# First setup pass of a graph-attention kernel: one chunk ahead of the first step, the other seven inside the first block

### What is the reference?

```python
Xw  = einsum('hnd,hde->hne', Xh, W)                # "values"
f1  = einsum('hnd,hd->hn', Xw, V[:, 0, :, 0])      # varies along i (query)
f2  = einsum('hnd,hd->hn', Xw, V[:, 1, :, 0])      # varies along j (neighbour)
sig = sigmoid(f1[:, :, None] + f2[:, None, :])
att = masked_softmax(adj * sig, adj != 0)
Xc  = (att @ Xw) of all heads, side by side
emb = mlp_block(batchnorm(Xc))
out = mlp_block(elu((att @ emb) @ W.T))
x   = layernorm(x + out)
x   = layernorm(x + x@w0 + (adj@x)@w1 + (adj@adj@x)@w2 + (adj@adj@adj@x)@w3)
```

### What was edited?

Ahead of the first step only chunk 0 goes through setup: its head products with two more columns (w times v2, halved) so that f2 comes out beside the values. The f1 of the first 2048 queries of pair 0 is made as a product of a 64x128 matrix of equal columns with x, which leaves f1 on all 128 partitions of PSUM; ScalarE reads the first step's f1 from there, and VectorE copies it to `f1_rows`. The other 28 value tiles and the f1 chunks for DRAM are made behind each step of the first block, whose loops are unrolled on every engine. The mask loads are issued right after the first x loads. The head matrices come as full diagonal blocks, with no memset ahead. Cut to its core:

```diff
 # sync
-            with sp.Fori(0, CHUNKS // 2) as i:
-                for c in range(2):
-                    sp.wait_ge(set_mm[c], i + START)
-                    sp.dma_start(cin[:, c], xT_view[:, :, ds((2 * i + c) * CHUNK, CHUNK)]).then_inc(set_in[c], 16)
...
+            sp.dma_start(v_sb[:], v12).then_inc(wv_in, 16)
+            sp.dma_start(wT_sb[:], head_wT).then_inc(wv_in, 16)
+            sp.dma_start(cin[:, 0], xT_view[:, :, 0:CHUNK]).then_inc(set_in[0], 16)
+            sp.dma_start(w_aug[:, :, 0:P], head_w).then_inc(w_in, 16)
+            for k in range(1, QUARTERS):
+                sp.dma_start(x_half[:, k - 1], xT[0:P, k * CHUNK:(k + 1) * CHUNK]).then_inc(x_half_in, 16)
...
 # sync, read_adjacency, at the end of step t (after the spill)
+                    if b == 0 and t == 0 and j:
+                        store_f1(j)
+                    if b == 0 and t == 3:
+                        if j == 0:
+                            store_f1(0)
+                        if j + 2 < CHUNKS:
+                            load_columns(j + 2)
...
 # tensor
+            def value_tile(tile, at, slot):
+                t = tile % CT
+                for q in range(PAIRS):
+                    mm = pe.matmul(at[:, q * WCOLS:(q + 1) * WCOLS], cin[:, slot, q, t * P:(t + 1) * P], w_aug[:, q, :],
+                                   start=True, stop=True)
+                return mm
+            def wide_f1(hh, acc):
+                a = slice(D * hh, D * (hh + 1))
+                for k in range(QUARTERS):
+                    if k:
+                        pe.wait_ge(x_half_in, 16 * (QUARTERS - 1))
+                    mm = pe.matmul(acc[:, k * BANK:(k + 1) * BANK], wv_wide[a, :],
+                                   x_half[a, k - 1] if k else cin[a, 0, 0], start=True, stop=True,
+                                   tile_position=(D * hh, 0))
+                mm.then_inc(f1_wide, 1)
+            def chunk_f1(ch):
+                c = ch % 2
+                pe.wait_ge(set_in[c], 16 * (ch // 2 + 1))
+                if ch:
+                    pe.wait_ge(f1_staged[1 - c], (ch - 1) // 2 + 1)
+                for q in range(PAIRS):
+                    mm = pe.matmul(psB[:, 2 * BANK:3 * BANK], wv_cols[:, q, :], cin[:, c, q, :],
+                                   start=q == 0, stop=q == PAIRS - 1)
+                mm.then_inc(f1_mm, 1)
+            def ahead(j, t):
+                if j == 0 and t == 0:
+                    pe.wait_ge(wv_cols_ready, 1)
+                    chunk_f1(0)
+                ch = j + 1
+                if ch < CHUNKS:
+                    if t == 1:
+                        chunk_f1(ch)
+                    pe.wait_ge(set_in[ch % 2], 16 * (ch // 2 + 1))
+                    tile = ch * CT + t
+                    pe.wait_ge(values_ready, tile - 3)
+                    value_tile(tile, psB[:, 3 * BANK:4 * BANK], ch % 2).then_inc(values_mm, 1)
...
+            for t in range(CT):
+                mm = value_tile(t, psB[:, t * BANK:(t + 1) * BANK], 0)
+            mm.then_inc(values_mm, 1)
+            wide_f1(0, psA)
+            pe.wait_ge(values_ready, 1)
+            wide_f1(1, psB)
...
+                        for j in range(ITERS):
+                            for t in range(STEPS):
+                                end = t == STEPS - 1
+                                step(j, t, 0, acc, j == 0 and t == 0, j == ITERS - 1 and end)
+                                ahead(j, t)
 # scalar
+            for j in range(ITERS):
+                for t in range(STEPS):
+                    if j == 0 and t == 1:
+                        act.wait_ge(started, 1)
+                    scores(0, 0, j, t)
+                    if j == ITERS - 1 and t == 1:
+                        for c in range(2):
+                            act.wait_ge(values_mm, NT - 3)
+                            act.wait_ge(f1_stored[c], 16 * CHUNKS // 2)
+                        load_f1(1)
 # scalar, scores
+                    if initial and j == 0 and t == 0:
+                        act.wait_ge(f1_wide, hh + 1)
+                        f1 = (psA, psB)[hh][:, :]
+                    elif initial and j == 0 and t == 1:
+                        act.wait_ge(f1_copied, hh + 1)
 # vector
+            def keep_values(tiles, src):
+                src = src.rearrange("p t (q e) -> p t q e", q=PAIRS)
+                dve.tensor_copy(values[:, tiles].rearrange("p t (q e) -> p t q e", q=PAIRS), src[:, :, :, 0:P])
+                dve.tensor_copy(f2_half[:, tiles].rearrange("p t (q h) -> p t q h", q=PAIRS), src[:, :, :, P:WCOLS]
+                                ).then_inc(values_ready, 1)
+            def kept_values(tile):
+                dve.wait_ge(values_mm, tile - 2)
+                keep_values(slice(tile, tile + 1), psB[:, 3 * BANK:3 * BANK + PAIRS * WCOLS].unsqueeze(1))
+            def stage_f1(ch):
+                c = ch % 2
+                dve.wait_ge(f1_mm, ch + 1)
+                if ch >= 2:
+                    dve.wait_ge(f1_stored[c], 16 * (ch // 2))
+                dve.tensor_copy(f1_stage[:, c], psB[:, 2 * BANK:3 * BANK]).then_inc(f1_staged[c], 1)
+            def behind(j, t):
+                tile = (j + 1) * CT + t - 1
+                if tile >= CT and tile < NT:
+                    kept_values(tile)
+                if j == 0 and t == 1:
+                    stage_f1(0)
+                if t == 2 and j + 1 < CHUNKS:
+                    stage_f1(j + 1)
...
+                    for hh in range(2):
+                        dve.wait_ge(tanh_done[0], hh + 1)
+                        dve.tensor_copy(f1_rows[:, 0, hh], (psA, psB)[hh][:, :]).then_inc(f1_copied, 1)
+                    for j in range(ITERS):
+                        for t in range(STEPS):
+                            first(0, j, t, last=j == ITERS - 1)
+                            behind(j, t)
```

More of the change, by code:

```diff
@@ L44 @@
 START = 1
-SETUP_LOADS = 16 * 6
+WCOLS = P + 2
 QUARTERS = SPAN // BANK
@@ L50, with gnn_kernel @@
 PARAMS = ["enc_g", "enc_b", "enc_mlp_b", "enc_mlp_g", "enc_mlp_beta", "dec_mlp_b", "dec_mlp_g", "dec_mlp_beta"]
-def gnn_kernel(nc, xT, adjT, head_w, head_wT, v1, v2_row, params, enc_wT, dec_wT, hop_w, out):
+def gnn_kernel(nc, xT, adjT, head_w, head_wT, v12, params, enc_wT, dec_wT, hop_w, out):
     f1_dram = nc.dram_tensor("f1_scratch", [H, N], F32, kind="Internal").ap()
@@ L80, in gnn_kernel @@
     const = placer(base)
-    w_sb = const("w_sb", [P, PAIRS, P])
+    w_aug = const("w_aug", [P, PAIRS, WCOLS])
     wT_sb = const("wT_sb", [P, PAIRS, P])
-    v_sb = const("v_sb", [P, PAIRS])
-    wv = const("wv", [P, PAIRS])
+    v_sb = const("v_sb", [P, PAIRS, 2])
+    wv = const("wv", [P, PAIRS, 2])
+    wv_wide = const("wv_wide", [P, P])
     wv_cols = const("wv_cols", [P, PAIRS, P])
@@ L89, in gnn_kernel @@
     ident = const("ident", [P, P])
-    ones = const("ones", [P, 32])
+    ones = const("ones", [P, P])
     minus_half = const("minus_half", [P, CT])
@@ L117, in gnn_kernel @@
     lhs = att("lhs", [P, STEPS, P])
-    v2_b = att("v2_b", [P, F])
     mid = placer(region + 4 * (PAIRS * N + NT * F + 2 * SPAN))
     cin = mid("cin", [P, 2, PAIRS, CHUNK])
+    x_half = mid("x_half", [P, QUARTERS - 1, CHUNK])
     ring_at = region + 4 * (PAIRS * N + NT * F + 2 * PAIRS * SPAN)
@@ L129, in gnn_kernel @@
     f1_stage = early("f1_stage", [P, 2, CHUNK])
-    prod = early("prod", [P, 2, CT, F])
     hop = placer(region)
@@ L157, in slots @@
             return [sem(f"{name}{i}") for i in range(n)]
-        weights_zeroed = sem("weights_zeroed")
         started = sem("started")
         weights_in = sem("weights_in")
+        w_in = sem("w_in")
         consts_set = sem("consts_set")
@@ L165, in gnn_kernel @@
         ident_set = sem("ident_set")
+        wv_in = sem("wv_in")
         wv_mm = sem("wv_mm")
         wv_ready = sem("wv_ready")
+        wv_cols_ready = sem("wv_cols_ready")
         set_in = slots("set_in")
-        set_mm = slots("set_mm")
-        f1_mm = slots("f1_mm")
-        set_copied = slots("set_copied")
+        x_half_in = sem("x_half_in")
+        f1_wide = sem("f1_wide")
+        f1_copied = sem("f1_copied")
+        f1_mm = sem("f1_mm")
         f1_staged = slots("f1_staged")
         f1_stored = slots("f1_stored")
-        f2_prod = slots("f2_prod")
-        f2_sum = slots("f2_sum")
-        f2_ready = sem("f2_ready")
+        values_mm = sem("values_mm")
+        values_ready = sem("values_ready")
         f1_in = slots("f1_in")
@@ L242, in gnn_kernel @@
         out_free = sem("out_free")
-        reused = [set_mm, set_copied, f1_staged, f1_stored, f2_sum, contracted, adj8_out, spilled,
+        reused = [contracted, adj8_out, spilled,
                   hop_evac, cast_done, hop_contracted]
@@ L266, in load_adj, with load_columns, store_f1 @@
                              ).then_inc(adj_in[t % STEPS], 16)
[L268 to L276, removed]
-            with sp.Fori(0, CHUNKS // 2) as i:
-                for c in range(2):
```

(133 more changed lines are left out.)

### What did one profiled run look like?

The page is one execution under the profiler, slowest core; times in us unless marked ns, Lnnn a source line. Parts: engine busy times, 40 slices in busy tenths (PEclk is TensorE's granted clock), DMA queues, the critical chain, the costliest instruction groups (busy, mean ns, idle before and its releaser), DMA issues.

```text
span 2451.1 us, 28405 instructions
## 1 busy us (share of the span) xinstructions
PE 2122.0 (87%) x9996; PEld 1075.7 (44%) x9996; DVE 1321.4 (54%) x1222; ACT 1901.9 (78%) x1014; POOL 32.0 (1%) x41
## 2 busy tenths in 40 slices
PE   5777787778778877779899999979999999999997
PEld 3222222222222222243333333334688888888886
DVE  5877786679878766676766676663111111112221
ACT  4899999999999999659999999744555555555553
POOL 0000000000000000000000000001000000000000
PEclk8999999999999999899999999989999999999999
DMA  4999844478996444238989888613333333333332
GB/s 159 355 324 325 295 192 192 179 270 314 338 328 235 194 179 191 112 151 319 353 303 348 302 333 313 229 52 137 129 90 90 90 92 96 90 87 99 106 111 86
DMA packets 182026, 501.64 MB, mean 205 GB/s; under 512 B 11456, under 2 KB 122176, under 8 KB 154208
## 3 DMA queue, kind: packets, MB, share of 16 engines
q1 hardware_dynamic: 176320, 467.49, 53.5%
q0 software_dynamic: 3328, 16.78, 2.0%
q10 hardware_dynamic: 2336, 16.81, 1.9%
HBM read 329.00 MB, written 172.03 MB: 204 GB/s over the span
## 4 chain that ended last, share of the span: by engine, by line
PE 49%; ACT 18%; issue 12%; DVE 11%; DMA 8%; SPq 0%; DVEq 0%; ACTq 0%; POOL 0%; POOLq 0%
PE psA L596 14%; PE psB L596 14%; DVE ring L875 8%; PE psA L468 8%; ACT ring L658 8%; ACT ring L672 6%; PE psB L572 5%; PE psB L474 3%; ACT ring L681 3%; DMA mask<-adj_scratch 3%; DMA adj_scratch<-mask 2%; PE psB L468 2%; DMA scores_scratch<-ring 2%; PE psA L437 1%; DMA cin<-in_xT 1%
## 5 line engine op out<-in xcount | busy, mean ns | idle before, releaser
L875 DVE TENSOR_TENSOR ring<-ring,mask 128x2048 f32<-128x2048 f32 x384 | 862.6, 2288 | 371.8 <-ACT ring L658 206.5
L468 PE MATMUL psA<-ring,lhs 128*64 128x512 f32 x3072 | 708.8, 607 | 241.0 <-DVE ring L875 222.2
L672 ACT ACTIVATE ring<-f_rows,f_half 128x2048 f32<-128x2048 f32 x384 | 746.3, 1988 | 43.9 <-PE psA L468 11.4
L791 ACT ACTIVATE adjr<-adj 128x2048 fp32r<-128x2048 uint8 x192 | 368.0, 1917 | 325.5 <-PE psA L596 164.8
L468 PEld LDWEIGHTS psA<-ring,lhs 128*64 128x64 f32 x3072 | 237.0, 139 | 713.6 <-issue 621.6
L658 ACT ACTIVATE ring<-ring 128x4096 f32<-128x4096 f32 x128 | 460.9, 3601 | 0.0
L596 PE MATMUL psA<-q,adjr 128*128 128x512 f32 (+1 forms) x1536 | 350.5, 389 | 0.0
L596 PE MATMUL psB<-q,adjr 128*128 128x512 f32 (+1 forms) x1536 | 350.1, 389 | 0.0
L596 PEld LDWEIGHTS psA<-q,adjr 128*128 128x128 f32 x1536 | 288.4, 188 | 60.2 <-issue 0.5
L596 PEld LDWEIGHTS psB<-q,adjr 128*128 128x128 f32 x1536 | 288.4, 188 | 59.8
L474 PE MATMUL psB<-ring,ones 128*32 128x512 f32 x2048 | 246.2, 598 | 0.0
(11 more groups left out here) (91 smaller groups left out, 729.2 us busy)
## 6 DMA issues: line engine op xcount, KB each, us to landing
scores_scratch<-ring SPq DMA_DIRECT2D x64, 2048.0 KB, 7.5
ring<-scores_scratch SPq DMA_DIRECT2D x64, 2048.0 KB, 8.5
mask<-in_adjT SPq DMA_DIRECT2D x64, 1024.0 KB, 8.7
adj<-adj_scratch SPq DMA_DIRECT2D x192, 256.0 KB, 2.6
mask<-adj_scratch SPq DMA_DIRECT2D x128, 256.0 KB, 6.5
f_rows<-f_scratch ACTq DMA_DIRECT2D x16, 1024.0 KB, 8.2
adj_scratch<-mask SPq DMA_DIRECT2D x64, 256.0 KB, 8.7
xw_scratch<-products POOLq DMA_DIRECT2D x8, 1536.0 KB, 6.7
```

The lines of the kernel that those rows point to most:

```text
L468: mm = pe.matmul(acc[D * hh:D * hh + D, at], lhs[:, t, hh * D:(hh + 1) * D], ring[:, t, hh, at], start=first, stop=last, tile_position=(0, ...
L672: act.activation(ring[:, t, hh], f1_rows[:, q, hh], ACT.Tanh, bias=f2_half[:, ds(j * STEPS + t, 1), 2 * q + hh], scale=0.5).then_inc(tanh_ ...
L791: act.activation(adjr[:, s].rearrange("p t x -> p (t x)"), adj8[:, s], ACT.Copy).then_inc(cast_done[s], 1)
L875: dve.tensor_tensor(ring[:, t, hh], ring[:, t, hh], m, ALU.mult).then_inc(masked[t], 1)
```

### How fast was the old version?

| what | value |
|---|---|
| median time | 2455.97 us |
| profiled execution | 2452.75 us, span 2451.1 us |
| ScalarE busy | 1901.9 us, 78% |
| TensorE busy | 2122.0 us, 87% |
| VectorE busy | 1321.4 us, 54% |
| stretch 100 to 200 us: ScalarE | 100.00 of 100 us |
| stretch 100 to 150 us: TensorE, VectorE, DMA share | 37.65 us, 39.58 us, 0.91 at 324 GB/s |
| stretch 50 to 70 us: granted TensorE clock | 0.61, then 0.50 |
| mask cast on VectorE, 128x2048 | 1223 ns |
| scores to DRAM, 2048 KB, issue to landing | 7.5 us |

### What happened to the run time?

Run time went down by 1.1%.

The changed kernel took 2427.03 us (median; 2421.97 to 2433.42) against 2455.15 us for the kernel before (2450.67 to 2458.07; six runs, the 2455.97 us above being the median of the first three): ratio 0.9890, 95% interval 0.9879 to 0.9901, 28 us faster.

A forecast was written before the change was run, and what follows sets the result against it. The prediction took ScalarE to bound the first block, so its start counts: 34 us freed, less 2 us for slow contractions and busier DMA and 5 us at the block's end, gives 27 us. It predicted 2429 us, range 2420 to 2441 us.

The forecast's parts named there:

- 34 us at the start: First block: ScalarE's gapless-equivalent start moves from 50.3 us to 16 us, so 34 us come free.
- ScalarE as the clock of the first block: First block: ScalarE bounds it, idle for only 7.6 us between 75 and 340 us; what counts is when it starts.
- The start, estimated at 16 us: ScalarE's start after the change: first tanh at 14 us, plus 2 us for the second head's f1.
- Loads and the small product: Setup ahead of the first tanh: loads and the small product with v, estimated at 7 us.
- low clock: First head's f1 passes: 512 columns take 0.94 us while the clock is low, about half of that later.
- The second head's f1: Start of the first block: the second head's f1 costs ScalarE another 2 us after the first tanh at 14 us.
- The moved work fits beside the scores: First block's steps: new products add about 1.1 us, copies 0.6 us; TensorE and VectorE both stay under 7.58 us.
- The forecast's way to no gain: TensorE's products and VectorE's copies wait for each other; 32 steps grow 1 us each, 2455 us; same 0.05.
- 2 us off for slow first contractions and busier DMA: First block: 2 us taken off the gain for slow first contractions and DMA that is busier.
- 5 us off at the end of the block: First block's end: ScalarE waits for the last f1 chunk's store, queued behind a 2 MB scores store; 5 us lost.
- A step of 7.58 us: First block, ScalarE: a step needs two tanh of 1.988 us and an exp of 3.601 us, 7.58 us.

### Why was the prediction right?

The kernel became 28 us faster, 2455.15 to 2427.03 us; 27 us were forecast, from 34 us at the start less 2 and 5 us of new stops. The main cause is the one that the forecast named: in the first block ScalarE sets the pace, and it now begins its first tanh at 16.6 us instead of 36.0 us and is idle afterwards for 4.8 us instead of 14.7 us. The block ends 29.6 us earlier (300.5 to 270.9 us). In the forecast's own terms the traces give 36.0 + 14.7 - 16.6 = 34.1 us at the start, less 0.6 us and 4.2 us: 29.3 us.

- **ScalarE as the clock of the first block.** Right. With the changed kernel's first f1 sent through DRAM, so that its first two tanhs came later and little else changed, the block ended 15.0 us later and the kernel took 2440.33 us. With the loads of the kernel before merely put in a better order, setup untouched, that kernel took 2451.47 us against 2452.65 us beside it, no difference that can be told: a stop of 6.1 us was taken away, but the wait for the first contraction stayed (7.1 us, 6.7 us before) and one for the stores of scores grew from 0.9 to 4.1 us.
- **The start, estimated at 16 us.** Right in sum, off in its terms, and that the errors cancel is luck. The first tanh was put at 14 us, plus 2 us for the second head; it came at 16.6 us. Loads and the small product took the 6.2 us to the first head product (7 us estimated) and the head products 3.8 us instead of 2.5 us, and the first head's f1 took from 9.98 to 16.5 us instead of 4 to 5 us, since its passes began 0.85 us apart from 11.00 until 15.27 us, where the estimate let them speed up early. It named a low clock as the reason for slow passes; the granted clock reads 1.00 (2.4 GHz) from 10 to 20 us in both kernels, so that reason is not shown. The second head's f1, put at 2 us, cost ScalarE nothing in this trace: its passes ran partly beside those of the first head and ended at 18.3 us, while the first tanh ran until 18.6 us. The page "TensorE: Matmul & The Clock Gate" of the Trainium skill, in "Part 3: Packing small matmuls", says that products at different tile positions can run in the array at the same time; this trace agrees: products for psB begin at 13.56 us, while those for psA are still being started until 15.90 us.
- **The moved work fits beside the scores.** Right, and it is the part without which the rest is worth nothing. TensorE has 45.3 us of work in 50 us and VectorE 43.9 us (6.6 and 6.4 us a step, estimated 6.8 and 6.6 us), and ScalarE has no gap there. The forecast's way to no gain, handovers that make every step 1 us longer, did not come: a step takes 7.3 us before (286.43 to 293.73 us) and after (242.21 to 249.50 us). With the same chunks made ahead of the first contraction instead, at 1.36 us a tile there and back, ScalarE stood for 45.3 us after its first four steps and the kernel took 2468.61 us, slower than before the change.
- **2 us off for slow first contractions and busier DMA.** This term was too large: 0.6 us. TensorE's first contraction took from 31.3 to 39.2 us, yet ScalarE, four slots ahead, did not wait for it; it waited only 0.6 us, for VectorE's copy of f1. The DMA engines' share rose from 0.91 to 1.00, but ScalarE waited for no transfer in the block until its end.
- **5 us off at the end of the block.** 4.2 us, for the reason named: ScalarE's load of the next pair's f1 waits for the last f1 chunk to reach DRAM, and that store stands behind a 2 MB store of scores and lands 7.1 us after it was issued; in the kernel before, without such a store ahead, the load went out 1.8 us after the f1 store was issued. With ScalarE's load one step later the gap was gone and the block ended 2.9 us earlier, in spite of a first tanh 1.35 us later.
- **A step of 7.58 us.** Slightly too long: steps follow each other every 7.29 us (242.21 to 249.50 us), since one activation begins about 0.1 us before the one ahead of it ends. The sum uses the long durations only for the start of the kernel before, where it gives 50.3 us against 36.0 + 14.7 = 50.7 us in the trace.
- **What stays open.** Of the 29.6 us by which the first block ends earlier, the traces have 26.6 us left at the end of the third block (772.15 to 745.58 us) and 23.3 us at the end of the span, while the medians show 28 us; the profiled execution before took 2.4 us less than its median and the one after 3.4 us more. So that 28 us measured lie so near the 27 us forecast is in part luck. ScalarE's longest wait for a store of scores in the third block is 3.7 to 4.8 us in all four traces that have the changed start, and at most 1.8 us in the two that have the old one. Why the stores fall so was not tried, nor what f2 as columns or the head matrices as full blocks are worth by themselves.

### What carries over to other kernels?

Before a setup pass is made faster, ask what the first step of the bounding engine needs, make only that, and put the rest behind the steps of that engine where the other engines have room; here some 1.5 us of room a step on VectorE and 1.8 us on TensorE took in work that made the block end 41 us later when it stood in front. Count the stops that come after the start too, and expect that a stop removed alone may return as the next wait; here 4.0 of 6.1 us did. A small transfer that a busy engine waits for in its own order should not be issued right behind a large one; where it has to be, let the engine ask for it a step later.

### What did the runs show of the hardware?

The f1 products of the two heads use different halves of the array's rows. Although the program issues all of the first head's products ahead of the second's, the second's began at 13.56 us, and three passes of the first head began after that (14.41, 15.27 and 15.90 us). The second head was ready 1.8 us after the first; its eight passes alone would take 3.4 us at 0.43 us each, by estimate.

The same opening instructions did not run equally fast: TensorE's passes of 512 columns began 0.85 us apart at first and 0.43 us apart later, and where this turned differed between executions. The weight loads of the f1 products in the changed kernel show it:

```profile
...
15.27 0.33 PEld L471 LDWEIGHTS psA<-x_half,wv_wide 64*128 64x128 f32 x1 [0.35 <-issue]
...
16.41 0.19 PEld L471 LDWEIGHTS psB<-x_half,wv_wide 64*128 64x128 f32 x1 [0.24 <-issue]
...
```

In the execution with the other chunks made ahead of the first contraction such loads took 0.19 us from 11.74 us on, and in the one with ScalarE's load a step later still 0.33 us at 18.65 us. The first pass of f1 began at 10.95 us with the chunks ahead, 9.98 us in the changed kernel and 10.64 us with the later load; the first tanh came at 15.03, 16.61 and 17.96 us. The granted clock reads 1.00 (2.4 GHz) from 10 to 18 us in all three and does not show this turn.

In the run with f1 sent through DRAM, the round trip of one row of f1, store and spread load together, kept ScalarE waiting from the issue at 20.03 us to the first tanh at 27.75 us, 7.7 us, and the second tanh began 6.4 us after the first, having waited 4.4 us for its row.
